# A fused block on eight cores: two roundings to FP4 levels as one, norms and copies on another engine

## The edit

Chunk r's tokens and chunk r-1's hidden rows lie side by side in one buffer of 960 columns (704 hidden, 256 token columns) and are rounded together: one set of scales in the odd slot, one spread and join in the even slot, one pass for sizes and one for signs on ScalarE, one product with scales on GpSimd. The first round holds tokens alone, the ninth hidden rows alone. Both norms are computed on ScalarE as x * rs + (-mean * rs), where VectorE gives -mean and ScalarE scales it by rs. The copies of turned rows out of PSUM are done by ScalarE.

```diff
-def fp4_scales(nc, dve, x, nb, b, scale_out):
+def fp4_scales(nc, dve, x, at, b, scale_out):
...
-    bm, sc, rc = (b[n][:, 0:nb] for n in ("bm", "sc", "rc"))
+    bm, sc, rc = (b[n][:, at] for n in ("bm", "sc", "rc"))
...
+        HB, ALL = CT * NBH, CT * (NBH + NBX)
+        buf = {n: kf.sb(n, [P, ALL, FB]) for n in ("ab", "lev", "up", "sg", "ax", "hx", "q")}
+        buf.update({n: kf.sb(n, [P, ALL]) for n in ("bm", "sc", "rc")})
...
+        def rounds(r):
+
+            return slice(0 if r else HB, ALL if r < NCH else HB)
...
# TensorE
-                pe.wait_ge(hq_sb, upto(c))
+                pe.wait_ge(rounded, upto(c + 1))
...
-                pe.wait_ge(xq_sb, upto(c))
+                pe.wait_ge(rounded, upto(c))
...
# ScalarE
             def root_x(c):
                 act.wait_ge(moments_x, upto(c))
                 nc.scalar.activation(sd_x[:, :], mv_x[:, :, 1], ACT.Ln, bias=const["eps"][:, 0:1])
                 act.drain()
-                act.wait_ge(n_in, upto(c - 1))
-                nc.scalar.activation(rs_x[:, :], sd_x[:, :], ACT.Exp, scale=-0.5).then_inc(rooted_x, 1)
+                nc.scalar.activation(rs_x[:, :], sd_x[:, :], ACT.Exp, scale=-0.5)
+                act.drain()
+                for i in range(CT):
+                    nc.scalar.activation(at_x[:, i:i + 1], le_x[:, i:i + 1], ACT.Copy, scale=rs_x[:, i:i + 1])
+                act.drain()
+                act.wait_ge(scale_out, upto(c - 1))
+                for i in range(CT):
+                    last = nc.scalar.activation(token_rows("hx", i), X[:, c * CT + i, :], ACT.Identity,
+                                                scale=rs_x[:, i:i + 1], bias=at_x[:, i:i + 1])
+                last.then_inc(n_in, 1)
+                act.drain()
...
+            def x_copy(t):
+                act.wait_ge(x_T, upto(t))
+                act.wait_ge(scored, upto(t - 3))
+                nc.scalar.copy(xs[:, t % 3, :], x_bank).then_inc(x_s, 1)
+
+            def sizes_and_signs(r):
+                act.wait_ge(h_sb, upto(r - 1, CT))
+                act.wait_ge(rounded, upto(r - 1))
+                at = rounds(r)
+                nc.scalar.activation(buf["ax"][:, at, :], buf["hx"][:, at, :], ACT.Abs).then_inc(absed, 1)
+                nc.scalar.activation(buf["sg"][:, at, :], buf["hx"][:, at, :], ACT.Sign).then_inc(signs, 1)
...
             root_x(0)
+            sizes_and_signs(0)
...
                 if has(odd, NCH):
-                    signs_of_h(odd)
+                    sizes_and_signs(odd + 1)
+                if odd < 0 and has(t + 1, NT):
+                    x_copy(t + 1)
...
-                if has(even, NCH):
-                    signs_of_x(even)
...
                 if one:
                     probabilities(t - 1)
+                if odd >= 0 and has(t + 1, NT):
+                    x_copy(t + 1)
...
# VectorE
             tokens_moments(0)
+            scales(0)
...
-                if has(even - 1, NCH):
-                    spread_hidden(even - 1)
+                if has(even, NCH + 1):
+                    spread(even)
                 if two:
                     turn_probabilities(t - 2)
-                if odd < 0 and has(t + 1, NT):
-                    x_copy(t + 1)
-                if has(even - 1, NCH):
-                    quantise_hidden(even - 1)
-                if has(even, NCH):
-                    tokens_norm(even)
+                if has(even, NCH + 1):
+                    quantised(even)
                 if has(odd, NCH):
                     gated(odd)
-                if has(odd - 1, NCH):
-                    rows_norm(odd - 1)
                 if one:
                     maximum(t - 1)
-                if has(even, NCH):
-                    quantise_tokens(even)
+                if has(odd, NCH):
+                    scales(odd + 1)
                 if three:
                     attention_sum(t - 3)
-                if odd >= 0 and has(t + 1, NT):
-                    x_copy(t + 1)
```

More of the change, by code:

```diff
@@ L1008, in fp4_scales, with fp4_spread @@
     dve.drain()
-def fp4_spread(nc, dve, xabs, nb, b):
-    ab, lev, up = b["ab"][:, 0:nb, :], b["lev"][:, 0:nb, :], b["up"][:, 0:nb, :]
-    nc.vector.tensor_tensor(out=ab, in0=xabs, in1=bcast(b["rc"][:, 0:nb], FB), op=ALU.mult)
+def fp4_spread(nc, dve, xabs, at, b):
+    ab, lev, up = b["ab"][:, at, :], b["lev"][:, at, :], b["up"][:, at, :]
+    nc.vector.tensor_tensor(out=ab, in0=xabs, in1=bcast(b["rc"][:, at], FB), op=ALU.mult)
     dve.drain()
@@ L1020, in fp4_spread, with fp4_join @@
     dve.drain()
-def fp4_join(nc, dve, nb, b):
-    ab, lev, up = b["ab"][:, 0:nb, :], b["lev"][:, 0:nb, :], b["up"][:, 0:nb, :]
+def fp4_join(nc, dve, at, b):
+    ab, lev, up = b["ab"][:, at, :], b["lev"][:, at, :], b["up"][:, at, :]
     nc.vector.tensor_scalar(up, up, WHOLES, WHOLES, ALU.add, ALU.subtract)
@@ L1036, in fp4_levels @@
 def fp4_levels(nc, dve, x, xabs, nb, b, scale_out, absed):
-    fp4_scales(nc, dve, x, nb, b, scale_out)
+    at = slice(0, nb)
+    fp4_scales(nc, dve, x, at, b, scale_out)
     absed()
-    fp4_spread(nc, dve, xabs, nb, b)
-    fp4_join(nc, dve, nb, b)
+    fp4_spread(nc, dve, xabs, at, b)
+    fp4_join(nc, dve, at, b)
 MERGE_TURNS, MERGE_STEPS = 6, 10
@@ L1098, in quantised_window_pass @@
         wg, wu, wd = kf.sb("wg", [P, F0]), kf.sb("wu", [P, F0]), kf.sb("wd", [P, 3, D])
[L1099 to L1102, removed]
+        HB, ALL = CT * NBH, CT * (NBH + NBX)
+        buf = {n: kf.sb(n, [P, ALL, FB]) for n in ("ab", "lev", "up", "sg", "ax", "hx", "q")}
+        buf.update({n: kf.sb(n, [P, ALL]) for n in ("bm", "sc", "rc")})
         st_x, mv_x = kf.sb("st_x", [P, CT, 6]), kf.sb("mv_x", [P, CT, 2])
         st_n, mv_n = kf.sb("st_n", [P, CT, 6]), kf.sb("mv_n", [P, CT, 2])
-        sd_x, rs_x = kf.sb("sd_x", [P, CT]), kf.sb("rs_x", [P, CT])
-        sd_n, rs_n = kf.sb("sd_n", [P, CT]), kf.sb("rs_n", [P, CT])
-        xn, xq = kf.sb("xn", [P, CT, D]), kf.sb("xq", [P, CT, D])
+        sd_x, rs_x, le_x, at_x = (kf.sb(n, [P, CT]) for n in ("sd_x", "rs_x", "le_x", "at_x"))
+        sd_n, rs_n, le_n, at_n = (kf.sb(n, [P, CT]) for n in ("sd_n", "rs_n", "le_n", "at_n"))
         xqT = kf.sb("xqT", [P, CT * P])
-        gs, h, hq = kf.sb("gs", [P, CT, F0]), kf.sb("h", [P, CT, F0]), kf.sb("hq", [P, CT, F0])
+        gs = kf.sb("gs", [P, CT, F0])
         hqT = kf.sb("hqT", [P, CT, 3, P])
@@ L1112, in quantised_window_pass @@
         w_ps, w_sb = kf.sem("w_ps"), kf.sem("w_sb")
[L1113 to L1117, removed]
+        moments_x, n_in = kf.sem("moments_x"), kf.sem("n_in")
+        moments_n, normed = kf.sem("moments_n"), kf.sem("normed")
+        absed, scale_out, signs, signed, rounded = (kf.sem(n) for n in ("absed", "scale_out", "signs", "signed", "rounded"))
         xq_ps, xq_T = kf.sem("xq_ps"), kf.sem("xq_T")
@@ L1143, in _, with hidden_rows, token_rows @@
             fetch(sp, later, later_in)
-        def blocks(ap):
-            return ap.rearrange("p a (n b) -> p (a n) b", b=FB)
+        def rounds(r):
+            return slice(0 if r else HB, ALL if r < NCH else HB)
+        def hidden_rows(name, i):
+            return buf[name][:, i * NBH:(i + 1) * NBH, :].rearrange("p n b -> p (n b)")
+        def token_rows(name, i):
+            return buf[name][:, HB + i * NBX:HB + (i + 1) * NBX, :].rearrange("p n b -> p (n b)")
         def heads(ap):
@@ L1237, in turns @@
                     for j, m in enumerate(FCH):
-                        last = nc.tensor.transpose(pF[0:m, i, j * P:(j + 1) * P], hq[:, i, j * P:j * P + m],
+                        last = nc.tensor.transpose(pF[0:m, i, j * P:(j + 1) * P], hidden_rows("q", i)[:, j * P:j * P + m],
                                                    const["ident"][:, :])
@@ L1248, in turn_x @@
                 for i in range(CT):
-                    last = nc.tensor.transpose(pF[:, 0, i * P:(i + 1) * P], xq[:, i, :], const["ident"][:, :])
+                    last = nc.tensor.transpose(pF[:, 0, i * P:(i + 1) * P], token_rows("q", i), const["ident"][:, :])
                 last.then_inc(xq_ps, 1)
@@ L1310, in root_n @@
                 act.drain()
-                act.wait_ge(normed, upto(c - 1))
-                nc.scalar.activation(rs_n[:, :], sd_n[:, :], ACT.Exp, scale=-0.5).then_inc(rooted_n, 1)
+                nc.scalar.activation(rs_n[:, :], sd_n[:, :], ACT.Exp, scale=-0.5)
+                act.drain()
+                for i in range(CT):
+                    nc.scalar.activation(at_n[:, i:i + 1], le_n[:, i:i + 1], ACT.Copy, scale=rs_n[:, i:i + 1])
+                act.drain()
+                for i in range(CT):
+                    last = nc.scalar.activation(E[:, c * CT + i, :], X[:, c * CT + i, :], ACT.Identity,
+                                                scale=rs_n[:, i:i + 1], bias=at_n[:, i:i + 1])
+                last.then_inc(normed, 1)
             def copies(t, c):
@@ L1416, in bias, with sign_scales @@
```

(38 more changed lines are left out.)

## What the kernel has to compute

```python
def fp4_quant_dequant(x):                      # blocks of 16
    scale = jnp.max(jnp.abs(xb), axis=-1, keepdims=True) / 6.0
    scale = jnp.maximum(scale, jnp.float32(1e-12))
    xn = xb / scale
    idx = jnp.searchsorted(_MID, jnp.abs(xn))
    q = _GRID[idx] * jnp.sign(xn) * scale
...
gate = fp4_linear(x, w_gate)                   # x: layer-normed tokens, 128 wide
y = fp4_linear(x, w_up)
h = jax.nn.silu(gate) * y                      # 352 wide
return fp4_linear(h, w_down)
...
x = x + _L0_ffn_ref(_layernorm(x, axis=-1), ...)
x = x + _L1_attn_ref(_layernorm(x, axis=-1), ...)   # its first part: windows of 32 tokens
```

## Where the time went without the edit

| | |
|---|---|
| time, median of 3 runs | 1843.54 us (1842.39 to 1856.63) |
| profiled execution, its own time | 1858.23 us |
| its span (slowest core) | 1856.4 us |
| span of the 8 cores | 1838.7 to 1856.4 us |
| busy share of the span, PE / DVE / ACT / POOL | 87% / 76% / 73% / 34% |
| busy in 840 to 880 us, PE / DVE / ACT / POOL | 33.01 / 33.59 / 23.40 / 9.88 of 40 us |
| granted TensorE clock there | 1.00 |
| first and last of the 8 products of hidden levels and signs (L1478) | 740.2 and 948.6 us |

### Profiler output for the unedited kernel

The page is one execution under the profiler, slowest core; times in us unless marked ns, Lnnn a source line. Parts: engine busy times, 40 slices in busy tenths (PEclk is TensorE's granted clock), DMA queues, the critical chain, the costliest instruction groups (busy, mean ns, idle before and its releaser), DMA issues. The chain is left out here.

```text
span 1856.4 us, 45488 instructions; the slowest of 8 cores (1838.7 to 1856.4 us)
## 1 busy us (share of the span) xinstructions
PE 1614.1 (87%) x17925; PEld 927.6 (50%) x17925; DVE 1406.2 (76%) x2222; ACT 1358.3 (73%) x2571; POOL 636.7 (34%) x1010
## 2 busy tenths in 40 slices
PE   4599999999999996578787779569999999999996
PEld 2122222222222224456665667446777777777775
DVE  4899999999999954688863636257767788788772
ACT  3189999999999996446553444236778899898995
POOL 1011001111101100123222413247667777777771
PEclk8599999999999998799998989778889999999998
DMA  6300010000000003000001120020100111010000
GB/s 201 99 1 2 1 37 2 2 13 25 2 1 2 2 2 99 5 1 1 1 1 24 45 45 1 21 60 2 38 14 14 39 25 39 25 42 22 2 2 8
DMA packets 60227, 44.87 MB, mean 24 GB/s; under 512 B 26212, under 2 KB 55336, under 8 KB 59248
## 3 DMA queue, kind: packets, MB, share of 16 engines
q1 hardware_dynamic: 58432, 41.18, 8.0%
q10 hardware_dynamic: 1584, 0.79, 0.2%
HBM read 33.76 MB, written 8.19 MB: 23 GB/s over the span
## 5 line engine op out<-in xcount | busy, mean ns | idle before, releaser
L874 DVE TENSOR_REDUCE fa_mxb<-fa_pM 128x2 f32<-128x1024 f32 x512 | 587.6, 1218 | 18.2 <-PE fa_pM L754 18.1
L862 ACT ACTIVATE fa_pexp<-fa_pS 128x512 f32<-128x512 f32 x1024 | 543.2, 599 | 33.7 <-PE fa_pS L792 19.5
L804 PE MATMUL fa_pO<-fa_pexp,A_vst 128*32 128x256 f32 x4096 | 330.8, 391 | 8.0 <-ACT fa_oS L854 5.8
L754 PE MATMUL fa_pM<-A_kst,A_qst 51*128 51x512 bf16 x1024 | 256.5, 396 | 30.6 <-DVE fa_mxb L874 19.1
L792 PE MATMUL fa_pS<-A_qst,A_kst 51*128 51x512 bf16 x1024 | 277.2, 386 | 1.7 <-ACT A_qst L842 1.7
L693 POOL CAST fa_mpart<-fa_mx 128x4 bf16<-128x4 f32 x64 | 12.4, 193 | 518.5 <-DVE fa_mx L878 518.5
L2430 POOL TENSOR_TENSOR D_qc<-D_qc,D_qs 128x256 f32<-128x256 f32 x256 | 178.2, 728 | 5.9 <-DVE D_ss L2332 5.7
L792 PEld LDWEIGHTS fa_pS<-A_qst,A_kst 51*128 51x128 bf16 x1024 | 69.1, 93 | 218.2 <-ACT fa_pexp L862 172.7
L804 PEld LDWEIGHTS fa_pO<-fa_pexp,A_vst 128*32 128x32 f32 x4096 | 84.2, 108 | 177.8 <-issue 115.4
L2057 PE MATMUL D_pj<-D_wqk,D_xs 128*128 128x512 f32 x256 | 144.8, 656 | 4.1 <-DVE D_ss L2332 1.8
L2465 POOL TENSOR_TENSOR D_qn<-D_qc,D_rn 128x512 f32<-128x512 f32 x128 | 129.5, 1043 | 0.2 <-POOL D_qc L2430 0.2
(11 more groups left out here) (308 smaller groups left out, 3183.9 us busy)
## 6 DMA issues: line engine op xcount, KB each, us to landing
stack_parts<-A_parts SPq DMA_DIRECT2D x24, 256.0 KB, 3.5
D_wqk<-L_ffn_Wqkv SPq DMA_DIRECT2D x6, 1024.0 KB, 6.8
D_wv<-L_ffn_Wqkv SPq DMA_DIRECT2D x6, 512.0 KB, 7.1
D_wo<-L_ffn_Wo SPq DMA_DIRECT2D x6, 512.0 KB, 4.0
A_qst<-stack_parts SPq DMA_DIRECT2D x12, 192.0 KB
A_kst<-stack_parts SPq DMA_DIRECT2D x12, 192.0 KB
D_w<-L_ffn_W SPq DMA_DIRECT2D x6, 341.0 KB
reorder<-Y SPq DMA_DIRECT2D x12, 128.0 KB, 1.8
```

Of the source, the lines that this page charges most:

```text
L754: last = nc.tensor.matmul(pair_bank(i)[:, r, :], qst[rows, gi % 2, jj, q0:q0 + P], kst[rows, gi % 2, jj, kb * 512:(kb + 1) * 512], start=T ...
L804: last = nc.tensor.matmul(pO[32 * j:32 * j + 32, cols], vst[:, n // NQ % 2, kt, j, :], pe_[:, kt % 2, j, cols], start=(kt == 0 and half == ...
L862: nc.scalar.activation(pe_[:, kt % 2, j, :], score_bank(place["scores", n, kt, j]), ACT.Exp, scale=float(HD0) ** -0.5).then_inc(e_sb, 1)
L874: nc.vector.tensor_reduce(mxb[:, qt, 2 * jj:2 * jj + 2, kb], pair_bank(i), AX.X, ALU.max).then_inc(max_sb, 1)
```

## Expected

The prediction took a ring of about 29.7 us, TensorE and VectorE close to each other; 1.4 us later less 0.9 overlapped gave 0.5 us a ring, 4 us over eight chunks: 1846 us, 1829 to 1860.

## Timing with the edit

The kernel now needs 1.2% more time.

The changed kernel took 1871.37 us, median of 4 runs (1863.07 to 1975.13), against 1843.99 us before. The medians include executions in which the cores of one die ran at a lower clock; the ratios leave those out. The ratio is 1.0122, 95% interval 1.0081 to 1.0164: the change made the kernel 1.2% slower, about 22 us.

A forecast was written before the change was run, and what follows sets the result against it.

The forecast's parts named there:

- The prediction's 29.7 us: Fused block: a ring of about 29.7 us per pair of slots, one chunk of the inner layer in each.
- VectorE loses work, and little of that lies on the path: Ring of the fused block: VectorE loses about 5 us of work per ring, little of it on the path.
- its sum: Per ring: 1.4 us less 0.9 for waits that it overlaps, so 0.5 us, 4 us over eight chunks.
- ScalarE's stretch puts the copy of turned rows 0.7 us later: Odd slot: ScalarE gets some 2.8 us more work; the copy of turned rows ends at 848.9 instead of 848.2.
- the path that the prediction drew through ScalarE's output copies and the projection: Odd slot: the path goes through ScalarE, the projection and the copy of turned rows at 847.92; output copies end at 847.9.
- In the even slot the wider passes come 0.7 us later: Even slot: spread and join add about 1.6 us ahead of the maximum, token norm (0.6) and copy (0.29) leave: 0.7 later.

## Review

### Why the prediction was wrong

The prediction was 1846 us (1829 to 1860) with three chances in four of no change by more than 1%; the time rose by 1.2%. The main cause of the slower kernel is the merged rounding: with it alone, norms and copies left on VectorE (the tokens' norm, 0.60 us, in the odd slot), the kernel took 1.0124 of the time before, much as with the whole change (1.0122); with the norms and copies on ScalarE alone it took 1.0027, not resolved from 1. Of the 21.0 us that core 0 lost in the fused pass, 13.6 lie in its four steady rings (a ring is a pair of slots, with one chunk of the gated layer): one took 30.65 us before and 33.0 to 34.4 after. (The prediction's 29.7 us is a mean that takes in the shorter first rings.)

- **VectorE loses work, and little of that lies on the path: right in direction, and not enough.** VectorE's busy time fell by 21 us over the kernel, 2.6 a ring where the prediction had about 5. The step that failed is the next: the prediction took the tokens' rounding out of the even slot and added its width to the spread and join there, but did not place the merged scales, so their place cost nothing in its sum. In the program they stand in the odd slot between the maximum and the sum of the attention rows, on which TensorE's next turning of rows (a transpose) depends. Before, the scales of the hidden rows stood ahead of the maximum and those of the tokens in the even slot. In the kernel after, the sum started at 856.00 us though its projection had ended at 853.91, and TensorE idled 2.52 us for 0.64. Four extra products, 1.92 us, at that place of the kernel before took 1.0114 of its time by themselves, and their four steady rings took 136.2 us together, as did those of the kernel after (122.6 before).

- **A cost that the sum did not have: an instruction held by another engine.** The last instruction of the scales, 60 columns, took 1.83 us, and with GpSimd's 960-column product released behind it 0.19 us. It had started 0.04 us behind that product of 1.82 us and ended with it. The Trainium skill, page "SBUF — State Buffer", section "Who interferes with whom", says that VectorE in a two-port mode and GpSimd take a shared pair of ports for a whole instruction and that issue order, not shape, decides who blocks. By that rule, the traces agree: with the order turned, both ran at full speed. The kernel before had the collision too, in the norm of the rows (1.68 us for two instructions that take 0.60 uncontended), ahead of the maximum, where it cost less. Yet this was not worth anything alone: with the hold removed the kernel took 1.0111, because VectorE then waited 1.64 us for the exponential.

- **ScalarE's stretch puts the copy of turned rows 0.7 us later: the term was too small, and its path was another.** From the first root of the rows' norm to the output copies ScalarE took 5.96 us for 2.36 before, 3.6 more where the prediction had 2.8; the norms alone took 0.44 us each where it had at most 0.29. But the path that the prediction drew through ScalarE's output copies and the projection is not there: in the kernel after the projection started at 850.07 us, ahead of the copies of its slot at 853.81. With separate roundings the stretch fits into idle time where the clock holds (rings of 30.7 to 31.1 us for 30.65). With the merged one ScalarE's exponential ends about as late as VectorE's sum starts, so either hides the other.

- **In the even slot the wider passes come 0.7 us later: right in direction, a third of the size.** Measured from the turning of rows to the products behind the turned hidden rows, the stretch took 14.69 us for 14.45, on core 0 of both.

- **Missing altogether: the clock.** The granted clock of TensorE was 1.00 in the steady rings before on seven of 8 cores. After, it fell to half for some 3 us in each of them. Behind a wait of 3.06 us sixteen products took 3.27 us for 1.95. On cores that ran the same program, with norms and copies moved alone, rings with a dip took 32.5 us and without one 31.0. So most rings grew by 3.75 us (34.4 for 30.65), and in core 0's trace this is 1.9 up to the turning of rows (12.33 us for 10.45, the late sum), 0.25 from there to the products behind the turned hidden rows, and 1.63 behind them (7.38 for 5.75), where the dip lies. The ring of 33.0 us had a dip too, right behind the turning, and a later wait absorbed it. The Trainium skill, page "TensorE: Matmul & The Clock Gate", section "HAM oscillation — how this bites in real kernels", describes the same course: a wait in every turn of a loop, and each turn starting at half rate. By that rule a repeated wait costs more than its length, and the delayed sum agrees in three rings of four: 1.92 us put in, 3.7 out. The fourth gave 2.1, and the kernel before is a case on the other side: a wait of 2.90 us in every ring, and no dip on seven cores.

- **The start.** The three spacings ahead of the steady rings grew by 5.6 us. The merged scales wait there 1.79 and 3.76 us for the tokens' norm in the first two, the same 60-column instruction took 1.83 us again, and the stretch at half clock in the third grew from some 6 to some 16 us. How much of the 5.6 each gives was not measured.

Taking the lateness away brought little back. With GpSimd's product released later and the exponential moved ahead of sizes and signs, TensorE idled 0.88 us ahead of the turning for 2.52, but the kernel took 1.0102, and the mean ring 33.1 us for 34.05. The trace says why: GpSimd's product then lay over VectorE's first pass of the spread, which took 1.85 us for 1.09, and three of four rings still had the dip. The one without it took 31.8 us, 1.15 above the ring before: 0.23 up to the turning, and 0.92 in the stretch behind it (15.37 us for 14.45), of which the held pass can give 0.76, an estimate from its length. What is left for the wider passes is small, as in the kernel after.

What stays open: why the clock dips. The wait that it follows was 2.90 us in the kernel before, without a dip, and 3.06 in the kernel after, with one; but with norms and copies moved alone some cores dipped at a shorter wait (at most 2.5 us in the waits of core 6, which had rings of 32.5 us). Untested too is the kernel after with the sum put ahead of the scales, which would test the place by itself. That a delay at this place is enough for the steady rings' loss is shown; that the loss goes when the place is changed is not.

### What to carry to other kernels

When two pieces of work are merged on an engine, ask first where in its order the merged piece stands and which short instruction stands behind it; the sum of busy time says nothing of that. Price a place, not only a length: an engine that is busy three quarters of the time can have no room just ahead of the instruction that feeds the critical one. When a stall is found, look at what else ends at the same time before expecting its whole length back, and expect a new wait in a loop to cost some clock besides. When an instruction of another engine is moved to end a collision, look at what it lies over next.

### What the runs showed of the hardware that was not expected

- A 60-column VectorE instruction took 1.83 us when it started 0.04 us behind a GpSimd product of 1.82 us, and 0.19 us when it came ahead of it; the product was 1.82 to 1.83 us in both cases.
- A 960-column product of VectorE with two inputs took 1.85 us when it started 0.98 us behind GpSimd's product of 1.82 us, and 1.09 us when that had ended before.
- A dip of TensorE's clock to 0.50 for some 3 us added 1.63 us to a ring behind the wait for turned hidden rows, and nothing right behind the turning of rows, where the later wait was shorter instead (1.90 us for 3.06).
- A granted clock of 0.81, between the two levels: with GpSimd's product released later and the exponential moved ahead, cores 0, 1, 4 and 5 had it in the steady rings, with matmuls evenly slower (32 of the projection in 4.55 us for 3.84), while the other four had 1.00 with short dips. The ring was 32.7 to 34.0 us on core 0 and 31.8 to 33.7 on core 2. With ScalarE's order changed alone no core had it there, and six cores of the kernel before had it from 1239 to 1399 us, so it does not go with the edit.
